# Quadratic attention in a graph layer: denominators from the keys' product with themselves, scaled after the eviction

**Profiler page.** The page is one execution under the profiler, slowest core; times in us unless marked ns, Lnnn a source line. Parts: engine busy times, 40 slices in busy tenths (PEclk is TensorE's granted clock), DMA queues, the critical chain, the costliest instruction groups (busy, mean ns, idle before and its releaser), DMA issues.

```text
span 216.6 us, 4115 instructions
## 1 busy us (share of the span) xinstructions
PE 179.6 (83%) x1329; PEld 114.2 (53%) x1330; DVE 129.1 (60%) x375; ACT 92.7 (43%) x192; POOL 65.1 (30%) x76
## 2 busy tenths in 40 slices
PE   3879969998996989999696548789999999998520
PEld 2455424664553655577475545436667667655410
DVE  2776779989999795516647858562344444334200
ACT  3335473756473666101240431204675675574200
POOL 0188888000000000000000000511556564555532
PEclk9999988999999999999999855559999999999995
DMA  5859600000000000399900120122311242232430
GB/s 126 275 66 359 224 3 0 3 0 5 3 0 3 3 2 3 105 333 363 350 14 2 47 74 0 47 80 89 71 34 32 48 64 43 55 48 41 57 51 6
DMA packets 14329, 16.96 MB, mean 78 GB/s; under 512 B 2446, under 2 KB 11211, under 8 KB 14315
## 3 DMA queue, kind: packets, MB, share of 16 engines
q1 hardware_dynamic: 11195, 13.18, 19.1%
q0 software_dynamic: 2832, 3.51, 9.2%
q10 hardware_dynamic: 288, 0.07, 0.2%
HBM read 14.20 MB, written 3.12 MB: 80 GB/s over the span
## 4 chain that ended last, share of the span: by engine, by line
PE 29%; DMA 27%; DVE 26%; issue 12%; ACT 4%; POOL 1%; SPq 1%; POOLq 0%; DVEq 0%
DMA out_dram<-A_space,dest_i 22%; PE ps L1169 7%; DVE arena L772 4%; PE ps L1238 4%; PE ps L1224 4%; PE ps L1152 4%; DVE arena L763 3%; PE ps L1346 3%; DVE arena L758 2%; PE ps L1133 2%; DMA x2n_rows<-y 2%; DMA x_sb<-x_dram 2%; DVE ss L806 2%; ACT yT L567 1%; DMA gT<-x2n_rows,token_i 1%
## 5 line engine op out<-in xcount | busy, mean ns | idle before, releaser
L579 ACT ACTIVATE arena<-ps,ones_c 125x626 f32<-125x626 f32 x40 | 29.3, 782 | 18.8 <-PE ps L1152 18.7
L511 POOL DMA_INDIRECT out_dram<-A_space,dest_i x14 | 22.2, 1588 | 23.9 <-DMA out_dram<-A_space,dest_i 22.9
L1361 PE MATMUL ps<-arena,hT_uT 128*128 x112 | 26.9, 383 | 2.9 <-DVE A_space L1048 1.8
L1346 PE MATMUL ps<-arena,yT 128*128 x56 | 28.3, 631 | 1.1 <-DVE yT L1039 0.6
L666 ACT ACTIVATE hT_uT<-ps,cols_sb 128x128 f32<-128x128 f32 x56 | 16.0, 368 | 30.5 <-PE ps L1354 30.5
L495 POOL DMA_INDIRECT gT<-x2n_rows,token_i x1 | 1.3, 1297 | 87.7 <-DVE token_i L1014 87.7
L1361 PEld LDWEIGHTS ps<-arena,hT_uT 128*128 128x128 f32 x112 | 20.2, 190 | 6.1 <-issue 3.9
L772 DVE TENSOR_TENSOR arena<-arena,w 128x630 f16<-128x630 f16 (+1 forms) x48 | 21.4, 485 | 0.0
L1152 PE MATMUL ps<-qkT 32*125 32x313 f32 x160 | 18.5, 480 | 2.0 <-ACT arena L579 2.0
L495 POOL DMA_INDIRECT qkT<-x2n_rows,token_i x16 | 15.7, 980 | 13.6 <-DMA out_dram<-acc 9.1
L1044 DVE COPY hT_uT<-ps 128x512 f32<-128x512 f32 x14 | 9.7, 690 | 16.7 <-PE ps L1346 16.7
(11 more groups left out here) (202 smaller groups left out, 270.8 us busy)
## 6 DMA issues: line engine op xcount, KB each, us to landing
arena<-fw_dram SPq DMA_DIRECT2D x16, 512.0 KB, 8.1
wqkv_sb<-wqkvT_dram SPq DMA_DIRECT2D x2, 384.0 KB, 4.9
x2n_rows<-y SPq DMA_DIRECT2D x5, 125.0 KB
out_dram<-acc SPq DMA_DIRECT2D x1, 625.0 KB
gw_sb<-gw_dram SPq DMA_DIRECT2D x2, 256.0 KB
x_sb<-x_dram SPq DMA_DIRECT2D x2, 224.0 KB, 4.2
cst_sb<-cst_dram SPq DMA_DIRECT2D x1, 433.0 KB, 5.6
rows_sb<-rows_dram SPq DMA_DIRECT2D x1, 256.0 KB, 5.4
```

Source lines behind the costliest of these rows:

```text
L511: nc.gpsimd.indirect_dma_start(out=out[:, :], out_offset=bass.IndirectOffsetOnAxis(ap=dest_i[:, g:g + 1], axis=0), in_=y_all[:, g * C:(g + ...
L579: nc.scalar.activation(P[:, n % SLOTS, :, 0:HALF], ps[0:R, b:b + 2, 0:HALF], ACT.Square, bias=ones_c[0:R, 0:1]).then_inc(squares_ready, 1)
L1346: last = nc.tensor.matmul(ps[:, 0, 0:HID], xT_t[:, k, :], arena[:, bass.ds(e * EXPERT + k * HID, HID)], start=(k == 0), stop=(k == KC - 1))
L1361: last = nc.tensor.matmul(ps[:, 3, 0:C], hT_t[:, m, :], arena[:, bass.ds(e * EXPERT + (KC * HID + m * C), C)], start=(m == 0), stop=(m == ...
```

**Old kernel.**

- median of 3 runs: 219.8 us (218.62 to 220.63)
- profiled execution, its time: 219.03 us
- its span: 216.6 us
- TensorE busy: 179.6 us (83%)
- VectorE busy: 129.1 us (60%)
- ScalarE busy: 92.7 us (43%)
- GpSimd busy: 65.1 us (30%)

**Reference program.**

```python
kv_mod = jnp.einsum('bhni,bhnj,bhne->bhije', kn, kn, vN)
kv = jnp.einsum('bhnd,bhne->bhde', kn, vN)
vsum = jnp.sum(vN, axis=-2)[:, :, None, :]
y = A * jnp.einsum('bhni,bhnj,bhije->bhne', qn, qn, kv_mod) + scale ** 2 * Bc * jnp.einsum('bhnd,bhde->bhne', qn, kv) + scale ** 4 * Cc * vsum
y_norm, y = (y[..., :1], y[..., 1:])
y = y / y_norm
```

**Patch.** For one head the sum of (s + 1)² + 1 over all 625 keys is qᵀGq + 2 q·Σk + 1250, G being the keys' product with themselves. The change computes G and Σk once on TensorE (`key_products`), masks them by head on VectorE, multiplies them by the queries (`query_products`), and forms and inverts all denominators in rows (`denominators`). The products with ones go. ScalarE evicts each group unscaled and frees bank 4 (`raw_y`); TensorE spreads the inverses over the partitions (`spread_inverse`), and VectorE multiplies later (`y_scaled`). Queries and keys get a column of ones each; ScalarE's first square moves ahead of the last square root; GpSimd sets the mask. The bias step stays and moves later.

```diff
-S0 T3 S1 W0 S2 T4 W1 E S3 E W2
-S4 E E S5 W3 W4
-S6 E E E S7 W5 W6
-S8 E E E S9 W7 W8
-S10 E E E S11 W9
+S0 T3 S1 W0 G S2 T4 W1 E S3 E D0 W2
+S4 E D1 E S5 D2 W3 D3 W4
+S6 E D4 E E S7 W5 W6
+S8 E E E S9 W7 X W8
+S10 E E R0 E S11 W9
 S12 E E S13 W10 W11 W12
-S14 E E E S15 W13 W14
-S16 E E E S17 W15 W16
-S18 E E E S19 W17 W18
+S14 E E R1 E S15 W13 W14
+S16 E E R2 E S17 W15 W16
+S18 E E E S19 R3 W17 W18
 W19
...
-Y_AFTER = [6, 15, 20]
-Y_BIAS_AT = [15, 27, 37]
+SCALE_AFTER = [12, 17, 20]
+Y_BIAS_AT = [27, 35, 39]
+SUMS_AFTER = 6
...
+            then(nc.gpsimd.memset(own_head, 0.0))
+            for j in range(HG):
+                nc.gpsimd.memset(own_head[j * D:(j + 1) * D, j * D:(j + 1) * D], 1.0)
+                then(nc.gpsimd.memset(own_head[j * D:(j + 1) * D, 128 + j:129 + j], 2.0))
+            pool.sem_inc(mask_set, 1)
...
+                if u == NT - 1:
+                    square(0)
                 act.wait_ge(ss_ready, u + 1)
                 nc.scalar.activation(nrm[:, u, :], ss[:, u, :], ACT.Sqrt).then_inc(nrm_ready, 1)
...
+            def gq_out(t):
+                act.wait_ge(gq_ps, t + 1)
+                nc.scalar.copy(gq[:, t], ps[0:R, 5, 0:KC * GC].rearrange("p (m c) -> p m c", m=KC)).then_inc(gq_ready, 1)
+
+            def spread():
+
+                act.wait_ge(rden_ready, 1)
+                nc.scalar.copy(gq[:, :, :, 0:128].rearrange("p t m (j d) -> p (t m) j d", d=D),
+                               den_rows[:, :, :].rearrange("p t (m j) -> p (t m) j", m=KC).unsqueeze(3)
+                               .to_broadcast([R, NT * KC, HG, D])).then_inc(spread_ready, 1)
+
+            def raw_y(g):
+                m, a = g // 2, g % 2
+                act.wait_ge(pv_done, (g + 1) * NT)
+                nc.scalar.copy(v_col[:, :], ps[:, 4, HALF:HALF + 1]).then_inc(v_col_ready, 1)
+                act.wait_ge(v_col_ready, g + 1)
+                nc.scalar.activation(yT[:, m, a * HALF:(a + 1) * HALF], ps[:, 4, 0:HALF],
+                                     ACT.Identity, bias=v_col[:, 0:1]).then_inc(raw_out, 1)
...
-            def y_out(g):
+            def gram_out():
+
+                dve.wait_ge(gram_ps, 1)
+                dve.wait_ge(mask_set, 1)
+                nc.vector.tensor_tensor(gram[:, :, 0:128], ps[:, 5, 1:257].rearrange("p (m c) -> p m c", m=KC),
+                                        own_head[:, 0:128].unsqueeze(1).to_broadcast([128, KC, 128]), ALU.mult)
+                nc.vector.tensor_tensor(gram[:, :, 128:GC], ps[:, 5, 0:258:257].unsqueeze(2).to_broadcast([128, KC, HG]),
+                                        own_head[:, 128:GC].unsqueeze(1).to_broadcast([128, KC, HG]),
+                                        ALU.mult).then_inc(gram_ready, 1)
+
+            def denominators():
+
+                dve.wait_ge(gq_ready, NT)
+                q = q_rows.rearrange("p t (m c) -> p t m c", m=KC)
+                then(nc.vector.tensor_tensor(gq[:, :, :, 0:128], gq[:, :, :, 0:128], q, ALU.mult))
+                heads = den_rows[:, :, :].rearrange("p t (m j) -> p t m j", m=KC)
+                then(nc.vector.tensor_reduce(den_rows[:, :, :].rearrange("p t (m j) -> p (t m) j", m=KC),
+                                             gq[:, :, :, 0:128].rearrange("p t m (j d) -> p (t m) j d", d=D), AX.X, ALU.add))
+                then(nc.vector.scalar_tensor_tensor(heads, gq[:, :, :, 128:GC], 2.0 * N, heads, ALU.add, ALU.add))
+                nc.vector.reciprocal(den_rows[:, :, :], den_rows[:, :, :]).then_inc(rden_ready, 1)
+
+            def y_scaled(g):
                 m, a = g // 2, g % 2
...
+                dve.wait_ge(raw_out, g + 1)
+                dve.wait_ge(spread_ps, g + 1)
+                nc.vector.tensor_tensor(yT[:, m, a * HALF:end], yT[:, m, a * HALF:end], ps[:, 5, 0:end - a * HALF],
+                                        ALU.mult).then_inc(y_done, 1)
...
+                if n == 1:
+                    gram_out()
+                if n == SUMS_AFTER:
+                    denominators()
...
-                    pe.wait_ge(y_done, b // NT)
-                for weights, bank, width in ((v, 4, HALF + 1), (None, 5, PADDED)):
-                    for j in range(HG):
-                        h = m * HG + j
-                        left = ones_r[:, :] if weights is None else weights[:, kt, h * D:(h + 1) * D]
...
+                    pe.wait_ge(raw_out, b // NT)
+                for j in range(HG):
+                    h = m * HG + j
...
+            def key_products():
+
+                pe.wait_ge(qk_normed, NT)
+                pe.wait_ge(v_ready, NT)
+                for t in range(NT):
+                    for m in range(KC):
+                        last = nc.tensor.matmul(ps[:, 5, m * 129:(m + 1) * 129], qk[:, t, k_at[m]:k_at[m] + 128],
+                                                qk[:, t, C + 128 * m + m:C + 128 * m + m + 129],
+                                                start=(t == 0 and m == 0), stop=(t == NT - 1 and m == KC - 1), skip_group_check=True)
+                last.then_inc(gram_ps, 1)
+
+            def query_products(t):
+                pe.wait_ge(gram_ready, 1)
+                pe.wait_ge(qkT_ready, t + 1)
+                if t:
+                    pe.wait_ge(gq_ready, t)
+                for m in range(KC):
+                    last = nc.tensor.matmul(ps[0:R, 5, m * GC:(m + 1) * GC], qT[:, m, t * R:(t + 1) * R], gram[:, m, :],
+                                            start=True, stop=True, skip_group_check=True)
+                last.then_inc(gq_ps, 1)
+
+            def spread_inverse(g):
+
+                m, a = g // 2, g % 2
+                pe.wait_ge(spread_ready, 1)
+                if g:
+                    pe.wait_ge(y_done, g)
+                first, end = a * HALF, min((a + 1) * HALF, N)
+                for t in range(NT):
+                    n0, n1 = max(first, t * R), min(end, (t + 1) * R)
+                    if n0 < n1:
+                        last = nc.tensor.matmul(ps[:, 5, n0 - first:n1 - first], gq[:, t, m, 0:128], ident[0:R, n0 - t * R:n1 - t * R],
+                                                start=True, stop=True, skip_group_check=True)
+                last.then_inc(spread_ps, 1)
```

More of the change, by code:

```diff
@@ L100, with places @@
 UNITS = 2 * BURSTS
-CONSTS = 9
+CONSTS = 10
 LOOP = """
-S0 T3 S1 W0 S2 T4 W1 E S3 E W2
-S4 E E S5 W3 W4
-S6 E E E S7 W5 W6
-S8 E E E S9 W7 W8
-S10 E E E S11 W9
+S0 T3 S1 W0 G S2 T4 W1 E S3 E D0 W2
[3 more added lines that the diff above has]
+S10 E E R0 E S11 W9
 S12 E E S13 W10 W11 W12
-S14 E E E S15 W13 W14
-S16 E E E S17 W15 W16
-S18 E E E S19 W17 W18
+S14 E E R1 E S15 W13 W14
+S16 E E R2 E S17 W15 W16
+S18 E E E S19 R3 W17 W18
 W19
 """.split()
-def region_places():
-    at, n, unit = [], 0, 0
+def places():
+    at, edges, unit = {}, 0, 0
     for what in LOOP:
@@ L123, in region_places @@
         elif what == "E":
[L124 to L127, removed]
-    return at
-REGION_AT = region_places()
-Y_AFTER = [6, 15, 20]
-Y_BIAS_AT = [15, 27, 37]
+            edges += 1
+            if edges % GROUPS == 0:
+                at[f"region {edges // GROUPS - 1}"] = unit
+        else:
+            at[what] = unit
+    assert edges == GROUPS_ALL
+    return at
+AT = places()
+SCALE_AFTER = [12, 17, 20]
+Y_BIAS_AT = [27, 35, 39]
+SUMS_AFTER = 6
 def graph_layer(nc, x, esrc, edst, ew, cst, cols, rows, wqkvT, wprojT, gw1, gw2, gatew, fw1, fw2, fb2, out):
@@ L209, in graph_layer @@
         in_chunk = sb("in_chunk", [128, TILES])
-        qk = sb("qk", [R, NT, 2 * C])
+        qk_space = sb("qk_space", [128, NT * (2 * C + 2)])
+        qk = qk_space[0:R, :].rearrange("p (t c) -> p t c", t=NT)
+        q_rows = qk[:, :, 0:C]
+        k_at = (C + 1, C + 129)
         v = sb("v", [R, NT, C])
@@ L227, in graph_layer @@
         temps = sb("temps", [128, H])
-        ones_r = sb("ones_r", [R, D])
         warm_pool = sb("warm_pool", [128, 2])
@@ L231, in graph_layer @@
         bv_col = sb("bv_col", [128, KC])
[L232 to L235, removed]
+        before_mlp = hT_uT[:, :, :, :].rearrange("p a k n -> p (a k n)")
+        GC = 128 + HG
+        gq = before_mlp[0:R, 0:NT * KC * GC].rearrange("p (t m c) -> p t m c", t=NT, m=KC)
+        gram = before_mlp[:, NT * KC * GC:(NT + 1) * KC * GC].rearrange("p (m c) -> p m c", m=KC)
+        own_head = before_mlp[:, (NT + 1) * KC * GC:(NT + 1) * KC * GC + GC]
+        den_rows = sb("den_rows", [R, NT, H])
         y = sb("y", [R, NT, C])
@@ L325, in graph_layer @@
         y_done, carried, bv_in = sem("y_done"), sem("carried"), sem("bv_in")
+        mask_set, gram_ps, gram_ready, gq_ps, gq_ready = (sem(n) for n in ("mask_set", "gram_ps", "gram_ready", "gq_ps", "gq_ready"))
+        rden_ready, spread_ready, spread_ps, v_col_ready, raw_out = (
+            sem(n) for n in ("rden_ready", "spread_ready", "spread_ps", "v_col_ready", "raw_out"))
         pool_step, keys_ready, parts_ready, far_ready = (
@@ L551, in qkT_out, with square @@
```

(91 more changed lines are left out.)

**After the run.** New time over old: 1.0094, so slower.

Over 20 runs the changed kernel took 221.75 us (220.77 to 223.01) and the kernel before 219.89 us (218.44 to 223.16): a ratio of 1.0094, 95% interval 1.0070 to 1.0119. Ratios leave out slow runs, those over 1.5% above the same kernel's fastest, and medians do not, so a ratio need not be the quotient of the two medians beside it. The forecast of 217.4 us and its range missed. The profiled execution after has a span of 220.6 us.

What follows compares the result with a forecast made beforehand. The prediction took VectorE to set the pace through most of the loop, TensorE only near its ends. Savings of 1.5 - 0.5 + 1.0 + 0.4 = 2.4 us gave 217.4 us, range 214.6 to 220.0.

Steps and rivals of the forecast that it cites:

- VectorE as the pace-setter through most of the loop: Loop: VectorE, busy 9.99 to 10.00 of 10 us, mostly sets the pace; TensorE only near the two ends.
- three evictions of 2.5 us out, cheaper operations in, 1.5 us less: VectorE in the loop: evictions become 0.55 us multiplications; sums, small operations and masking are added; net 1.5 us less.
- 0.5 us given back for waiting: Key products at a 0.83 clock, their masking early in VectorE's order: 0.5 us of waiting lost.
- 1,280-element operation: VectorE, denominators: a product and a reduction, 1.7 us each if scaled from 0.69 us for 512 elements.
- the new product: VectorE in the loop: each of three multiplications replacing the evictions takes 0.55 us.
- The strongest other side: Loop: ScalarE's copies delay the squares, TensorE stalls, VectorE waits at mask and query copies; about 221.5 us, no separate chance.
- The ten key products: Added on TensorE: ten key and ten query products at 0.25 us each, 5 us for both.
- 0.6 for masking: VectorE in the loop: masking the key products adds 0.6 us.
- The spread: TensorE: four spreads of 313 columns at about 0.6 us each, 2.4 us; one of them at the end.
- 0.7 us were saved rather than 1.0: Loop's end: three bursts without ones save 1.6 us, one spread costs 0.6, so 1.0 us saved.
- The 0.4 us behind the loop: Last group's copy, scale and bias chain becomes shorter than the aggregation beside it: 0.4 us saved.

**Why the prediction was wrong.**

The main cause: the new denominators make VectorE stop for 7.35 us in the middle of the loop, in front of one-hot rows that TensorE is about to need. TensorE ran dry, waited 4.45 us in three pieces, and then worked at a granted clock of 0.54 for 6 us. With nothing changed but the place of the denominators, three groups of rows later, the kernel took 218.07 us instead of 221.5 us on the same chip (12 runs each, 216.38 to 220.16 and 220.54 to 223.81), against 220.58 us for the kernel before.

- **What bounds the loop.** The forecast took VectorE as the pace-setter through most of the loop, because it was busy 10 of 10 us, and added up its busy time: three evictions of 2.5 us out, cheaper operations in, 1.5 us less, with 0.5 us given back for waiting. The durations were right or generous: 1.49 us for each 1,280-element operation against 1.7 forecast, 0.48 us for the new product against 0.55. But a sum of busy times has no place in it for a pause. The old cost came as three separate pauses; most of the new one came as a single lump, and the pause at that place grew from 3.3 to 7.35 us. Behind it TensorE set the pace, busy 27.48 of the 28 us from 60 to 88 us, and VectorE waited 2.76 us there for one of its spreads, so what TensorE had lost was not won back. Judging the loop by VectorE's busy time is the step that failed.
- **The wait that was not costed.** Of the 7.35 us, 3.38 us were a wait for the fifth copy of the query products. Those five products stand between other work in TensorE's order: the fifth began at 48.14 us, 2.1 us after VectorE had come to the denominators, and its copy at 49.01. They share one PSUM bank, so each also waits for ScalarE to copy the one before, but the trace shows one such wait only, of 0.59 us. The forecast allowed 0.5 us for all waits, and placed them at the mask, where VectorE lost under 0.1 us.
- **The wait alone was not enough.** With the product and the reduction left out, but a wait of 3.73 us kept, the kernel took 216.17 us, 1.7% below the kernel before. With the wait removed and the work kept, moved by two groups, it took 219.12 us (ratio 0.998), and TensorE still stood idle for 3.13 us. In these runs what counts is the length of the whole pause against the products that TensorE has in hand.
- **The clock, which the forecast had not reckoned with here.** Behind the starved stretch fourteen one-hot products took 1.23 us instead of 0.73. With 31 products of zeros put into the three waits, and VectorE's pause left alone, the clock stayed at 1.00 and the kernel took 219.14 us (ratio to the kernel before 0.9962, 0.9901 to 1.0024, where the changed kernel has 1.0094): level with the kernel before, although the pause was still there. 2.3 us of the earlier end of its loop belong to that stretch. The Trainium skill, in "TensorE: Matmul & The Clock Gate", Part 1 on the HAM clock gate, calls the throttled state the default, which activity releases. This trace agrees: 2.56 of 7 us busy, then a clock of 0.54.
- **The strongest other side.** The forecast named 221.5 us for the case that ScalarE's added copies delay the squares, while VectorE waits at the mask and for the query copies. The time came out, and so did the wait for the query copies. That ScalarE paces the loop did not, so the time was met partly by luck: with all of ScalarE's added work in place and only the denominators three groups later, the kernel was 1.25% faster than the kernel before, and in the changed kernel ScalarE itself waited 14.5 us for scores between 24 and 92 us.
- **Smaller terms.** The ten key products took 3.54 us rather than 2.5, since they fell into a stretch at the lower clock; at the higher one they took 2.50 us in other executions. VectorE finished its seventh group at 46.04 us instead of 45.02, 1.0 us later, near the forecast's 0.6 for masking and 0.5 for waiting; but it was 0.5 us of masking, and 0.6 us by which the one-hot operations of the first four groups took longer. The spread took 0.93 us rather than 0.6 at the end, so between the last one-hot product and the aggregation 0.7 us were saved rather than 1.0. The 0.4 us behind the loop came, and a little more: the aggregation has no break any more, and it was 3.0 us late at its start but 2.3 us at its last product.

A gain of the size forecast was within reach: 218.07 us, with the denominators three groups later, is 1.25% below the kernel before on its chip, and 217.4 us would have been 1.1% below 219.8. That the sizes agree is no proof of the sum: TensorE still waited 2.3 us in that kernel and its clock dipped, and the terms were not measured there one by one.

**What to carry to other kernels.**

When work moves within a producer's order, don't only add up busy times: write down when the consumer runs out of what the producer has made, and compare that with the longest pause that the new order makes, its wait included. Here one pause of 7.35 us cost more than three shorter ones, the longest of 3.3 us, and TensorE paid twice, once idle and once at its lower clock behind it. The Trainium skill's "Perfetto Trace Analysis", in Optimizing Scalar/DVE Operations, advises breaking up instructions where VectorE or ScalarE is not saturated but leaves gaps in other engines; no run here split one, but moving the whole lump by three groups was worth 1.5% (221.5 to 218.07 us).

**What the runs showed of the hardware.**

The granted clock fell although no single wait of TensorE was longer than 2.31 us: the waits were 2.31, 1.00 and 1.14 us with 0.7 us of products between them, and the products from 58.94 us on ran at the lower level. With waits of only 1.21 and 1.05 us it still dipped, to 0.72 at 59 to 65 us. Adding 31 products that compute nothing made the kernel faster. The level at the start of the loop also differed between executions, with hardly a change in the instructions ahead of it: 0.83 at 30 to 40 us in the changed kernel, 1.00 in the two kernels with later denominators and in the one with products of zeros, and the ten key products took 3.54 us in the one and 2.50 us in another.
